# The tail of a decoder layer: x2 added by a scaled identity, LayerNorm factors per tile, another order of clips, add and mult on GpSimd

## The edit

The down projection's PSUM tile begins with x2 times a scaled identity, so that the last LayerNorm reads the sum from PSUM, with its epsilon scaled to match. The first LayerNorm's factors are computed per tile. The up weights are rounded and clipped in halves, the second rounding after the LayerNorm factors, both clips after the gate product. The up projection's operand lies in two PSUM chunks that are copied and awaited apart. GpSimd rounds the down weights with add and mult (by 1.0) once both first clips are done, and VectorE clips from both sides. The gated product's copy in token order is written by transposes.

```diff
@@ GpSimd
             def round_second(h):
                 pool.wait_ge(w2_scaled, h + 1)
+                pool.wait_ge(ternary_ready, 2)
-                nc.gpsimd.tensor_scalar(w2q[:, half], pr_sb[:, half], -ROUND, -1.0, ALU.add, ALU.max)\
+                nc.gpsimd.tensor_scalar(w2q[:, half], pr_sb[:, half], -ROUND, 1.0, ALU.add, ALU.mult)\
                     .then_inc(w2_rounded, 1)
@@ ScalarE
-            def round_first():
+            def round_first(h):
                 act.wait_ge(w1_scaled, 1)
-                nc.scalar.activation(w1r, fc_sb, ACT.Copy, bias=-ROUND).then_inc(w1_rounded, 1)
+                nc.scalar.activation(w1r[:, :, halves[h]], fc_sb[:, :, halves[h]], ACT.Copy, bias=-ROUND)\
+                    .then_inc(w1_rounded, 1)
-            def rstd_of(k, tiles):   # Ln and Exp over all tiles, after mv_ready[k] >= tiles
+            def rstd_of(k, t, eps=eps_ln):   # Ln and Exp of tile t, after mv_ready[k] >= t + 1
-            def first_parts():
-                act.wait_ge(x2T_done, 1)
-                nc.scalar.activation(parts[:, 0], PB[:, 1, 0:HID].rearrange("p (c n) -> p c n", c=HC), ACT.Copy)\
-                    .then_inc(part1_ready, 1)
+            def first_parts(c):
+                act.wait_ge(x2T_done, c + 1)
+                nc.scalar.activation(parts[:, 0, c], operand(c), ACT.Copy).then_inc(part1_ready, 1)
             scale_first()
-            round_first()
+            round_first(0)
             take_last_attn(0)
             take_last_attn(1)
             sum_magnitudes(1, 0)
             sum_magnitudes(1, 1)
-            rstd_of(0, LT)
+            rstd_of(0, 0)
+            rstd_of(0, 1)
+            round_first(1)
             gate_exps()
             gate_log1p()
             gate_sigmoid()
             scale_second(0)
-            first_parts()
+            first_parts(0)
+            first_parts(1)
             scale_second(1)
-            rstd_of(1, 1)
+            rstd_of(1, 0)
             ...
-            rstd_of(2, 1)
+            act.wait_ge(last_eps_ready, 1)
+            rstd_of(2, 0, last_eps)
@@ VectorE
-            def clip_first():
-                dve.wait_ge(w1_rounded, 1)
-                nc.vector.tensor_scalar(w1q, w1r, -1.0, 1.0, ALU.max, ALU.min).then_inc(ternary_ready, 1)
+            def clip_first(h):
+                dve.wait_ge(w1_rounded, h + 1)
+                nc.vector.tensor_scalar(w1q[:, :, halves[h]], w1r[:, :, halves[h]], -1.0, 1.0, ALU.max, ALU.min)\
+                    .then_inc(ternary_ready, 1)
             def clip_second():
-                nc.vector.tensor_scalar(w2q, w2q, 1.0, None, ALU.min).then_inc(ternary_ready, 1)
+                nc.vector.tensor_scalar(w2q, w2q, -1.0, 1.0, ALU.max, ALU.min).then_inc(ternary_ready, 1)
-            def second_parts():   # one subtraction over PB[:, 1, 0:HID], after part1_ready >= 1
+            def second_parts(c):  # one per chunk, from operand(c), after part1_ready >= c + 1
-            def output_scale():   # o_mul = xmax / floor * down_c
-            def add_ffn():
-                nc.vector.scalar_tensor_tensor(x3p[:, 0], PB[:, 1, 0:HID], o_mul[:, 0:1], x2[:, 0], ALU.mult, ALU.add)\
-                    .then_inc(xp_ready, 1)
+            def input_factor():   # x2_factor = xinv * floor * down_inv
+            def scaled_identity():
+                nc.vector.tensor_scalar(x2_scale[:, :], ident[:, :], x2_factor[:, 0:1], None, ALU.mult)\
+                    .then_inc(x2_scale_ready, 1)
+            def last_floor():
+                nc.vector.tensor_scalar(last_eps[:, :], x2_factor[:, :], x2_factor[:, 0:1], LN_EPS, ALU.mult, ALU.mult)\
+                    .then_inc(last_eps_ready, 1)
             state_output(0)
-            clip_first()
             moments(0, 0)
             moments(0, 1)
+            apply_gated(0)
             sum_states(dve, 1)
-            state_output(1)
-            apply_gated(0)
             apply_gated(1)
             apply_rest()
+            state_output(1)
             times_y()
             magnitude_of(1)
             times_gate()
-            second_parts()
+            clip_first(0)
+            clip_first(1)
+            second_parts(0)
+            second_parts(1)
             moments(1, 0)
             relu_half(0)
             input_floor()
             first_half_max()
             relu_half(1)
             input_scale()
             invert_scale()
+            input_factor()
             round_first_half()
+            scaled_identity()
             clip_second()
-            output_scale()
             take_act_T()
-            add_ffn()
+            last_floor()
             moments(2, 0)
             apply_x3()
@@ TensorE
+        def operand(c):
+            return (PB[:, 1, 0:P], PD[:, 0, 0:P])[c]
             def gated_product():
                 for c in range(HC):
                     for i in range(DC):
-                        last = nc.tensor.matmul(PB[:, 1, c * P:(c + 1) * P], centre[:, int(i != c)], gated[:, i],
-                                                start=False, stop=(c == HC - 1 and i == DC - 1), skip_group_check=True)
-                last.then_inc(x2T_done, 1)
+                        last = nc.tensor.matmul(operand(c), centre[:, int(i != c)], gated[:, i], start=False,
+                                                stop=(i == DC - 1), skip_group_check=True)
+                    last.then_inc(x2T_done, 1)
                 for i in range(DC):
-                    last = nc.tensor.matmul(PB[:, 0, i * P:(i + 1) * P], gated[:, i], ident[:, :], start=False,
-                                            stop=(i == DC - 1))
+                    last = nc.tensor.matmul(PB[:, 0, i * P:(i + 1) * P], gated[:, i], ident[:, :], is_transpose=True,
+                                            start=False, stop=True, skip_group_check=True)
             def up_project(h):
-                pe.wait_ge(ternary_ready, 1)
-                pe.wait_ge(part1_ready, 1)
+                pe.wait_ge(ternary_ready, h + 1)
                 for k in range(2 * HC):
-                    if k == HC:
-                        pe.wait_ge(part2_ready, 1)
+                    pe.wait_ge((part1_ready, part2_ready)[k // HC], k % HC + 1)
             def down_project():
-                pe.wait_ge(ternary_ready, 2)
+                pe.wait_ge(x2_scale_ready, 1)
+                pe.wait_ge(xn_ready[1], 1)
+                nc.tensor.matmul(PB[:, 1, 0:HID], x2_scale[:, :], x2[:, 0], start=True, stop=False)
+                pe.wait_ge(ternary_ready, 3)
                 for c in range(FC):
                     pe.wait_ge(act_qT_ready[c // (FC // 2)], 1)
-                    last = nc.tensor.matmul(PB[:, 1, 0:HID], act_qT[:, c], w2q[:, c], start=(c == 0),
-                                            stop=(c == FC - 1))
+                    last = nc.tensor.matmul(PB[:, 1, 0:HID], act_qT[:, c], w2q[:, c], start=False, stop=(c == FC - 1))
```

More of the change, by code:

```diff
@@ L173, in decoder_layer @@
         act_qT = dBu16[:, FF:2 * FF].rearrange("p (c n) -> p c n", c=FC)
-        x3p = sb("x3p", [P, 1, HID])
+        x2_scale = sb("x2_scale", [P, P])
         x3 = sb("x3", [P, 1, HID])
@@ L184, in decoder_layer @@
         floor = sb("floor", [P, 1])
-        floor_inv = sb("floor_inv", [P, 1])
-        down_c = sb("down_c", [P, 1])
+        down_inv = sb("down_inv", [P, 1])
         hmax = sb("hmax", [P, 2])
@@ L190, in decoder_layer @@
         xinv = sb("xinv", [P, 1])
-        o_mul = sb("o_mul", [P, 1])
+        x2_factor = sb("x2_factor", [P, 1])
+        last_eps = sb("last_eps", [P, 1])
         PA = ctx.enter_context(nc.psum_tensor("PA", [P, 2, 512], f32))
@@ L298, in decoder_layer @@
         floor_ready = sem("floor_ready")
-        floor_inv_ready = sem("floor_inv_ready")
         first_max_ready = sem("first_max_ready")
-        down_c_ready = sem("down_c_ready")
+        down_inv_ready = sem("down_inv_ready")
         w1_scaled = sem("w1_scaled")
@@ L307, in decoder_layer @@
         wo_done = sem("wo_done")
-        xp_ready = sem("x3p_ready")
         stats_ready = [sem(f"stats{k + 1}_ready") for k in range(3)]
@@ L328, in decoder_layer @@
         xinv_ready = sem("xinv_ready")
-        mul_ready = sem("mul_ready")
+        x2_factor_ready = sem("x2_factor_ready")
+        x2_scale_ready = sem("x2_scale_ready")
+        last_eps_ready = sem("last_eps_ready")
         rounded = [sem(f"rounded_half{h}") for h in range(2)]
@@ L381, in reach @@
                 eng.wait_ge(s, value)
-        sources = (PA[:, :, 0:HID], PB[:, 0:1, 0:HID], x3p)
+        sources = (PA[:, :, 0:HID], PB[:, 0:1, 0:HID], PB[:, 1:2, 0:HID])
         block = ctx.enter_context(nc.Block())
@@ L652, in scale_first @@
                 nc.scalar.activation(fc_sb, fc_sb, ACT.Copy, bias=ROUND, scale=winv[:, 0:1]).then_inc(w1_scaled, 1)
+            def round_first(h):
+                act.wait_ge(w1_scaled, 1)
+                nc.scalar.activation(w1r[:, :, halves[h]], fc_sb[:, :, halves[h]], ACT.Copy, bias=-ROUND)\
```

(51 more changed lines are left out.)

## What the kernel has to compute

```python
x = layernorm(x + attention(x))                     # 16 heads of 128, 8 KV heads, softmax, output projection Wo
x = layernorm(x + mamba(ctx_1024, z=x))             # state scan y, then y * silu(x)
x = layernorm(x + ffn(x))

def ternary_quantize(w):
    scale = max(mean(abs(w)), 1e-5)
    return scale * clip(round(w / scale), -1, 1)

def ffn(x):                                         # c_fc, c_proj: 256 x 1024
    h = relu(x @ ternary_quantize(c_fc)) ** 2
    xmax = max(max(h, axis=-1), 1e-5)
    h = round(h / xmax * 255) / 255 * xmax
    return h @ ternary_quantize(c_proj).T
```

## The kernel as it stood

| | |
|---|---|
| time, median of 3 runs | 117.68 us (117.56 to 118.26) |
| profiled execution | 118.14 us; span of its slowest core 116.3 us (cores 113.2 to 116.3) |
| busy: PE, DVE, ACT, POOL | 103.0, 91.3, 90.0, 56.9 us |
| mean granted TensorE clock, by core | 0.967 to 0.984 |

### Its profile

How to read it: one execution, slowest core, us unless ns; L and a number is a source line. 1 busy time by engine, 2 the same in 40 slices (tenths; PEclk the granted TensorE clock), 3 DMA queues, 4 the chain that set the end, 5 groups by cost and what they waited for, 6 DMA issues and landing times. The chain is left out here.

```text
span 116.3 us, 1809 instructions; the slowest of 8 cores (113.2 to 116.3 us)
## 1 busy us (share of the span) xinstructions
PE 103.0 (89%) x527; PEld 73.0 (63%) x527; DVE 91.3 (79%) x164; ACT 90.0 (77%) x285; POOL 56.9 (49%) x64
## 2 busy tenths in 40 slices
PE   6699999989979998989999989999999998797340
PEld 6335556456848665849568848976777877585210
DVE  0002997898998997996999999999999999647441
ACT  4005869996989999999999999979997994768200
POOL 6013600698159329899360409027944345099500
PEclk9999999999999999999999999999999999999755
DMA  3999513182279957999530000000000000000001
GB/s 83 242 288 316 179 32 148 20 262 96 62 136 247 243 201 230 332 386 359 220 123 0 0 0 0 6 0 0 0 3 0 0 0 6 0 3 0 0 0 45
DMA packets 3548, 12.41 MB, mean 107 GB/s; under 512 B 426, under 2 KB 594, under 8 KB 3410
## 3 DMA queue, kind: packets, MB, share of 16 engines
q1 hardware_dynamic: 3538, 12.29, 34.1%
HBM read 12.13 MB, written 0.16 MB: 106 GB/s over the span
## 5 line engine op out<-in xcount | busy, mean ns | idle before, releaser
L985 DVE TENSOR_TENSOR_SCAN st<-dA,dBu 128x1024 f32<-128x1024 f32 x8 | 19.6, 2452 | 0.1
L621 ACT ACTIVATE probs<-PC,nbias,rinv 128x256 f32<-128x256 f32 x32 | 17.6, 563 | 0.3
L1427 PE MATMUL PC<-kT,qT 128*128 128x256 f32 x64 | 15.7, 386 | 1.8 <-DVE kT L938 0.7
L496 POOL TENSOR_SCALAR probs<-probs,rsinv 128x256 f32<-128x256 f32 x24 | 12.0, 517 | 8.6 <-DVE rsinv L1099 8.6
L1427 PEld LDWEIGHTS PC<-kT,qT 128*128 128x128 f32 x64 | 11.6, 190 | 7.1 <-issue 4.5
L506 POOL TENSOR_TENSOR y_acc<-y_acc,prod 128x512 f32<-128x512 f32 x6 | 10.6, 1773 | 10.6 <-DVE prod L996 10.6
L560 ACT ACTIVATE square<-qkv 128x128 bf16<-128x128 f32 x48 | 14.2, 297 | 1.3 <-DVE qkv L902 1.1
L1488 PE MATMUL PA<-wo_sb,attnT 128*128 128x256 f32 x64 | 15.0, 380 | 0.2 <-ACT attnT L706 0.2
L1468 PE MATMUL PD<-pT,qkv 128*128 128x512 f32 x28 | 13.3, 598 | 0.8 <-DVE pT L971 0.8
L636 ACT ACTIVATE dA<-dt,A 128x255 f32<-128x255 f32 x32 | 13.9, 505 | 0.0
L1488 PEld LDWEIGHTS PA<-wo_sb,attnT 128*128 128x128 f32 x64 | 11.8, 190 | 2.4 <-issue 1.0
(11 more groups left out here) (170 smaller groups left out, 226.3 us busy)
## 6 DMA issues: line engine op xcount, KB each, us to landing
w_sb<-in_w_qkvT SPq DMA_DIRECT2D x7, 512.0 KB, 7.2
b_all<-b_scratch SPq DMA_DIRECT2D x4, 512.0 KB, 10.9
wo_sb<-in_w_oT SPq DMA_DIRECT2D x1, 2048.0 KB, 19.3
c_all<-c_scratch SPq DMA_DIRECT2D x4, 256.0 KB, 11.8
w_sb<-in_c_fc SPq DMA_DIRECT2D x2, 512.0 KB, 19.2
w_sb<-in_c_projT SPq DMA_DIRECT2D x2, 512.0 KB, 6.5
xw<-in_x_w_first SPq DMA_DIRECT2D x2, 384.0 KB, 4.5
par<-in_params_ctx SPq DMA_DIRECT2D x1, 322.5 KB, 6.4
```

The source lines that it names most:

```text
L496: last = nc.gpsimd.tensor_scalar(probs[:, s % 2, t, j], probs[:, s % 2, t, j], rsinv[:, s % 2, t * REP + j:t * REP + j + 1], 1.0, ALU.mult ...
L621: last = nc.scalar.activation(probs[:, s % 2, t, j], PC[:, t, j * L:(j + 1) * L], ACT.Exp, bias=nbias[:, s % 2, k:k + 1], scale=rinv[:, s ...
L985: nc.vector.tensor_tensor_scan(st[:, :, :].rearrange("p n l -> p (n l)"), dA[:, k % 2].rearrange("p n l -> p (n l)"), dBu[:, k % 2].rearra ...
L1427: nc.tensor.matmul(PC[:, t, j * L:(j + 1) * L], qT[:, j * L + t * P:j * L + (t + 1) * P], kT[:, :], start=(j == 0), stop=False, skip_group ...
```

## A guess before measuring

With add and mult fast, GpSimd (ending near 106.0) no longer bounds; activations' rounding, transposes and copies do, to 108.1. Down projection ends near 109.7, moments start near 109.8 instead of 112.5, 2.7 us less: 115.0 us, range 113.8 to 117.6.

## Measured

New time over old: 0.9666, so faster.

| | before | changed |
|---|---|---|
| time, median | 117.66 us (4 runs, 117.56 to 118.26) | 113.77 us (4 runs, 113.27 to 114.57) |
| ratio to before, 95% interval | | 0.9666 (0.9591 to 0.9741) |
| profiled execution; span of its slowest core | 118.14; 116.3 us | 113.27; 111.4 us |
| mean granted TensorE clock, by core | 0.967 to 0.984 | 0.990 to 1.000 |
| start of the last scan to start of the last moments, slowest core | 22.37 us | 17.85 us |

A forecast was written before the change was run, and what follows sets the result against it.

The forecast's parts named there:

- right links: End of the kernel: two long links, GpSimd's two down-weight rounding calls of 3.63 us and VectorE's first clip of 2.2 us.
- 2.7 us: Last LayerNorm: its moments start near 109.8 instead of 112.5, so 2.7 us less.
- the eight matmuls: Down projection behind the activations' transposes and copies: 0.15 to 0.24 us per matmul, ending near 109.7.
- the second moments: LayerNorm ahead of the gate: start at about 96.6 instead of 97.6, gate and first down-weight scaling about 0.9 us earlier.
- The fork: GpSimd's down-weight rounding: add and mult at the fast rate ends near 106.0; if add stays slow, near 109.9.
- the other side: GpSimd's rounding stays slow with add: ends near 109.9, clip and matmuls at 112.5, kernel 117.8 us, not faster.
- the clip goes on behind the gate product, at about 100.4 to 102.7; the parts then are ready about 0.2 us earlier: VectorE's up-weight clip behind the gate: operand parts 0.2 us earlier, up projection and scale some 0.4 us earlier.
- The x2 addition: Behind the down projection: moments read PSUM directly, saving the 0.49 us addition and its hand-over.

## Review

### Why the prediction was wrong: right links, but 2.7 us where the tail gave 4.5

Predicted were 115.0 us, in a range of 113.8 to 117.6; the kernel takes 113.77 in place of 117.66. The main cause is the form of the GpSimd operation that rounds the down weights: by add and mult a 128x1024 call takes 1.04 us, by add and max 3.63, and in the kernel before two such calls (101.92 to 109.17) held up the end. Put back alone in the changed kernel, add and max cost 3.0 us (116.78 us); brought alone into the kernel before, add and mult gained 2.1 us (115.65 us). The second cause is the place of the first clip, VectorE's clip of the up weights: put back ahead of the LayerNorm moments, together with the second half of ScalarE's rounding, it cost 1.2 us (114.99 us). With the operation and the clip's place both put back, 117.79 us, nothing that can be measured is left.

The tail, from the start of the last scan to the start of the last moments, shrank from 22.37 to 17.85 us, by 4.52. Three steps, one after the other, lead from the one to the other: add and mult in the kernel before took 2.35 away (to 20.02; 0.85 of it in the eight matmuls of the down projection, which ran at a higher clock); the scaled identity, the factors per tile, the chunks, the transposes and the halved calls took 0.53 (to 19.49, the changed kernel with rounding and clip still ahead); the move of the rounding's second half and of the clip took 1.64 (to 17.85). In another order the shares differ: with add and max still in place that move gave 1.0 us. The forecast had 2.7 us for the tail. Of the 1.8 us that it lacked, about 1.3 lie ahead of the activations' scale (the clip and the second moments, below) and about 0.55 in the eight matmuls of the down projection.

- **The fork was seen and taken rightly, from a row that was misread.** The prediction named GpSimd's price as what decides, and made "add stays slow whatever stands second" the other side. No row of the kernel before had add with mult, so the choice was a bet. It drew on calls by mult and mult, at a mean of 1617 ns. That mean mixes four calls of 1.04, 1.41, 1.49 and 2.53 us, the longest beside VectorE's state scan (from 49.08 to 51.36); the fastest takes as long as add and mult, 1.04 us. The first and the last of the four, in the timeline of the kernel before:

```profile
23.23 1.04 POOL L483 TENSOR_SCALAR w_high<-w_sb 128x1024 fp32r<-128x1024 f32 x1
...
49.67 2.53 POOL L483 TENSOR_SCALAR w_high<-w_sb 128x1024 fp32r<-128x1024 f32 x1 [0.79 <-PE PA L1383]
```

The size did not matter here. An estimate: two calls of 1.6 us from 100.83 on would have ended near 104.1, ahead of the clip of the down weights at 105.24. The Trainium skill (GPSIMD Engine Reference, section "Elementwise — side-by-side cycle accounting") gives the shortest loop bodies 1.03 cycles an element; by that page an estimate for 1024 elements at its 1.2 GHz is 0.88 us. The trace has 1.04 us for a whole call by add and mult; for add and max, two operations as well, the measured 3.63 us decides.
- **The step that failed most: "the clip goes on behind the gate product, at about 100.4 to 102.7; the parts then are ready about 0.2 us earlier".** It carried the clip's 2.3 us over to the new place and put it in front of the operand's parts. Against the last scan, the reciprocal that scales the activations came 1.74 us earlier (from 106.53 - 90.11 = 16.42 to 104.27 - 89.59 = 14.68), where some 0.4 was forecast. The gate product has 0.4 us of the difference, as it came 1.33 us earlier (10.78 to 9.45) and not 0.9; the rest, 0.9 us, is the clip. In its new place the clip takes 1.29 us and lies inside the time that TensorE's product and ScalarE's copy need.
- **Why the clip's price fell.** The old 2.30 us were work and waiting. In the old place the clip started at 94.73, 0.1 us behind a GpSimd addition of 1.31 us, and GpSimd's next addition took 1.59 us beside it. In the changed kernel, where no clip stands beside it, that addition took 0.72 us. The rows of the kernel before, then that of the changed one:

```profile
94.63 1.31 POOL L506 TENSOR_TENSOR y_acc<-y_acc,prod 128x512 f32<-128x512 f32 x1 [3.47 <-DVE prod L996]
94.73 2.30 DVE L1086 TENSOR_SCALAR w_high<-softplus 128x2048 fp32r<-128x2048 bf16 x1
...
96.02 1.59 POOL L356 TENSOR_TENSOR y_acc<-y_acc 128x256 f32<-128x256 f32 x1
```

```profile
95.50 0.72 POOL L360 TENSOR_TENSOR y_acc<-y_acc 128x256 f32<-128x256 f32 x1
```

Put back to the old place, the halved clips took 2.89 us, so it isn't the halving that made them cheap. This fits the exclusive lock that the Trainium skill describes (SBUF — State Buffer, section "Who interferes with whom"): VectorE's fast tensor_scalar and GpSimd can't both hold the port pair that they share, and the one that starts first blocks the other. With GpSimd's wait for the clips taken away, it was GpSimd that was blocked, 1.50 us for a call of 1.04.
- **A term too small: the second moments.** Forecast as about 1.0 us earlier, at the end of the output projection as it was. Against the last scan they came 1.49 us earlier (7.47 to 5.98), since ScalarE now rounds only half of the up weights ahead of the last attention copies. These end 3.77 us after the start of the scan in place of 4.55, and the output projection 5.96 in place of 6.39; with both halves rounded ahead again they ended 4.63 and 6.47 us after it.
- **A term too large: the eight matmuls.** The prediction gave them 0.15 to 0.24 us each and 1.6 us in all, without a word on TensorE's clock. Before, they followed 1.82 us in which the profile shows TensorE without work, and from 106.41 on it had had eight transposes alone (0.80 us); the granted clock in them was 0.50, that is 1.2 of 2.4 GHz, and they took 1.90 us. In the changed kernel the clock was 1.00 and they took 1.05 us. The row of the kernel before:

```profile
109.94 1.89 PE L1563 MATMUL PB<-softplus,dBu 128*128 128x256 bf16 x8 [1.82 <-DVE softplus L1091]
```

The level isn't sure after such a gap: in the kernel with both causes put back, five cores took the slow level and three the fast one after the same wait of 1.9 us. The Trainium skill (TensorE: Matmul & The Clock Gate, section "What's actually happening") ties the clock to how busy TensorE has been. The rows agree so far: these eight matmuls ran below full clock only in the three kernels that had the gap.
- **The other side was priced too high.** Had add stayed slow, the prediction had 117.8 us, no gain. With add and max the changed kernel takes 116.78, 1.0% less than the kernel before (interval 0.4 to 1.7%), and its tail is 21.20 us where 22.4 was forecast: the calls start 11.26 us after the scan's start and not 12.6, for the same reason as above.
- **The x2 addition was rightly sized.** Given back to VectorE it lengthened the tail by 0.45 us (forecast 0.49 and its hand-over, with the factor's 0.19 us to come off), less 0.13 us at the last operation; in the time it doesn't show.

### What to carry to other kernels

Here the pair of operations, and not the size alone, set the price of GpSimd's tensor_scalar call: 3.63 us by add and max, 1.04 by add and mult, of one shape. So compare such forms by rows of the same shape before moving work, and call by call: a mean of four calls read 1.62 us where the call alone takes 1.04. The bounds cost VectorE nothing in a call that it made anyway (0.69 us with one, 0.68 with two).

When an operation moves, don't move its measured duration with it. Read which engine ran beside it, since a duration can be half waiting, as here the clip's 2.30 us on VectorE and the addition's 1.59 on GpSimd, and see whether the new place lies inside another engine's wait. For a change behind a fixed point, compare the time from that point to the end: where TensorE's clock was the same it repeated to 0.03 us from core to core, while whole times scattered by over 1 us.

### What the runs showed of the hardware that was not expected

GpSimd's calls of one shape, 128x1024 from float32, have two prices: 1.04 us by add and mult (to bfloat16) and by mult and mult (to fp32r, the shortest of four calls), 3.63 us by add and max. Calls by mult and mult that took longer, up to 2.53 us, show up in a mean as if the form were slower.

GpSimd did not hold off VectorE for a whole call. In the changed kernel with add and max, VectorE's rounding of a half of the activations started 0.2 us into GpSimd's second call and took 1.10 us in place of 0.49. In the kernel before, the same operation at 106.73 lay 1.2 us into such a call, ended well within it and took 0.49 us; with both causes put back it started 0.8 us into the call and took 0.48 us. Each holds on all eight cores, to 0.01 us. The rows of the changed kernel with add and max, then those of the kernel before:

```profile
101.23 7.24 POOL L465 TENSOR_SCALAR softplus<-w_sb 128x1024 bf16<-128x1024 f32 x2 [4.63 <-DVE w_high L1095]
...
105.05 1.10 DVE L1184 TENSOR_SCALAR st<-st,xinv 128x512 f32<-128x512 f32 x1
```

```profile
101.92 7.24 POOL L460 TENSOR_SCALAR softplus<-w_sb 128x1024 bf16<-128x1024 f32 x2 [4.31 <-ACT w_sb L658]
...
106.73 0.49 DVE L1174 TENSOR_SCALAR st<-st,xinv 128x512 f32<-128x512 f32 x1
```

The Trainium skill (SBUF — State Buffer, "Who interferes with whom") has the loser blocked for the whole instruction; here only the one near the start of the call was held up, by 0.6 us, and the measurement decides. Why the rest of a long call lets VectorE pass stays open.
